# Gated linear attention with a ternary FFN: diagonal and level 0 computed in one 96-column group, two checks and a state update moved

## The edit

The diagonal and level 0 become one group of matmuls, `diag_and_pairs`. q and q2 now lie interleaved in one tile `qq`, token by token, so that for each pair of tokens three of the four columns are read: q of the first, q2 and q of the second. VectorE copies the results out in two halves of four blocks of 64, each by a copy of two columns of three under `first_mask` and a copy of the third under level 0's mask; `raise_q` and `raise_k` stand between the halves. Two of the four checks of a tile move: `look(t, 2)` behind level 3, `look(t, 3)` behind `neg_gate`. `state_out` of the last two batch rows goes ahead of the last `heads_gate`.

```diff
-        q = a_("q", [P, G, C])
-        q2 = a_("q2", [P, G, C])
+        qq = a_("qq", [P, G, C, 2])
+        q2 = qq[:, :, :, 0]
+        q = qq[:, :, :, 1]
...
-            def diag(t, first):
+            def diag_and_pairs(t, first):
                 wait_alone(pe, g_out, t * NG + 7)
+                wait_alone(pe, q_ready, t * NQ + HP)
                 if not first:
                     wait_alone(pe, o_free, t * 2)
-                for g in range(G):
-                    for c in range(NSUB):
-                        for par in range(2):
-                            last = nc.tensor.matmul(ps[sub(c), bank_d[par], g * SUB:(g + 1) * SUB],
-                                                    k[head(par), g, sub(c)], q[head(par), g, sub(c)],
-                                                    start=True, stop=True)
-                last.then_inc(diag_done, 1)
+                    wait_alone(pe, st_out, t * B)
+                for gh in range(2):
+                    for i in range(G // 2):
+                        g = gh * (G // 2) + i
+                        for c in range(NSUB):
+                            for par in range(2):
+                                cols = qq[head(par), g, sub(c), :].rearrange("p (n two) r -> p n (two r)", two=2)[:, :, 1:4]
+                                last = nc.tensor.matmul(ps[sub(c), bank_d[gh][par], i * NPAIR:(i + 1) * NPAIR],
+                                                        k[head(par), g, sub(c)], cols, start=True, stop=True)
+                last.then_inc(lev_done, 1)
...
-                diag(t, first)
-                level(t, 0, first)
+                diag_and_pairs(t, first)
...
-            def diagonal(t):
-                wait_alone(dve, diag_done, t + 1)
-                src = ps[:, bank_d[0]:bank_d[1] + 1, :].rearrange("p h (g c) -> p h g c", c=SUB)
-                msk = eye.bitcast(I32).rearrange("p (o q c) -> p o q c", o=1, q=1)
-                nc.vector.copy_predicated(att[:], msk.to_broadcast([P, 2, G, SUB]), src).then_inc(diag_out, 1)
+            def pairs_out(t, gh):
+                blocks = slice(gh * (G // 2), (gh + 1) * (G // 2))
+                b0, b1 = bank_d[gh]
+                src = ps[:, b0:b1 + 1, 0:G // 2 * NPAIR].rearrange("p h (g n r) -> p h g n r", g=G // 2, r=3)
+                dst = att[:, :, blocks, :].rearrange("p h g (n two) -> p h g n two", two=2)
+                left = first_mask.bitcast(I32).rearrange("p (u o n two) -> p u o n two", u=1, o=1, two=2)
+                right = masks[:, 0, :].bitcast(I32).rearrange("p (u o n s) -> p u o n s", u=1, o=1, s=1)
+                shape = [P, 2, G // 2, SUB // 2]
+                if gh == 0:
+                    wait_alone(dve, lev_done, t * LEVELS + 1)
+                else:
+                    wait_alone(dve, diag_out, t * 3 + 2)
+                nc.vector.copy_predicated(dst, left.to_broadcast(shape + [2]), src[:, :, :, :, 0:2]).then_inc(diag_out, 1)
+                wait_alone(dve, diag_out, t * 3 + 2 * gh + 1)
+                op = nc.vector.copy_predicated(dst[:, :, :, :, 1:2], right.to_broadcast(shape + [1]), src[:, :, :, :, 2:3])
+                op.then_inc(lev_out if gh else diag_out, 1)
+
+            def pairs(t):
+                pairs_out(t, 0)
+                dve.wait_ge(lev_done, t * LEVELS + 1)
+                raise_q(t, 0)
+                raise_k(t, 0)
+                pairs_out(t, 1)
...
             def tile(t, first=False, last=False):
-                diagonal(t)
-                level(t, 0)
+                pairs(t)
                 level(t, 1)
...
                 level(t, 3)
-                if last:
-                    look(t, 2)
-                else:
+                look(t, 2)
+                if not last:
                     x_rest(t + 1)
...
                     neg_gate(t + 1)
+                    look(t, 3)
                 state_out(t, 0)
...
                 start_q(t + 1, 0, g_next(t, 5), t * 2 + 1)
-                look(t, 2)
                 if not first:
                     finish_x1(t - 1)
-                look(t, 3)
                 start_q(t + 1, 1, g_next(t, 5), t * 2 + 2)
-                heads_gate(t, 1)
                 state_out(t, 2)
                 state_out(t, 3)
+                heads_gate(t, 1)
                 heads_sum(t, 1)
                 head_means(t)
```

More of the change, by code:

```diff
@@ L63 @@
 NCHECK = NT * LOOKS
+NPAIR = 3 * (SUB // 2)
 HALVES = ((0, B // 2), (B // 2, B))
@@ L81, in level_masks @@
             for c in range(NSUB):
-                m[c * SUB + 2 * s * block:c * SUB + 2 * s * block + s, l, col] = 1.0
+                row = c * SUB + 2 * s * block
+                if l == 0:
+                    m[row + 1, l, col] = 1.0
+                else:
+                    m[row:row + s, l, col] = 1.0
     return m
@@ L100, in build @@
         bank_s = [6, 7]
-        bank_d = (bank_x, bank_o[0])
-        bank_lev = [tuple(bank_s), bank_d] + [tuple(bank_s)] * (LEVELS - 2)
+        bank_d = ((bank_x, bank_o[0]), tuple(bank_s))
+        bank_lev = [None, bank_d[0]] + [tuple(bank_s)] * (LEVELS - 2)
         pair_1 = [0, 2, 6]
@@ L120, in build @@
         ident = cst[:, 0:P]
-        eye = cst[:, P:NCST]
+        first_mask = cst[:, P:NCST]
         stats = small[:, 0:24].rearrange("p (b s) -> p b s", b=B)
@@ L252, in build @@
         lev_out = sem("lev_out")
-        diag_done = sem("diag_done")
         diag_out = sem("diag_out")
@@ L447, in level @@
                 wait_alone(pe, q_ready, t * NQ + HP + l)
-                if l == 0:
-                    if not first:
-                        wait_alone(pe, st_out, t * B)
-                else:
-                    wait_alone(pe, k_ready, t * LEVELS + l)
-                    if l == 1:
-                        wait_alone(pe, diag_out, t + 1)
-                    else:
-                        wait_alone(pe, lev_out, t * LEVELS + (1 if l == 2 else l))
+                wait_alone(pe, k_ready, t * LEVELS + l)
+                if l == 1:
+                    wait_alone(pe, diag_out, t * 3 + 2)
+                else:
+                    wait_alone(pe, lev_out, t * LEVELS + (1 if l == 2 else l))
                 for g in range(G):
@@ L764, in evacuate @@
                 act.wait_ge(g_done, n + 1)
-                nc.scalar.activation(dst, ps[0:dst.shape[0], bank_g[j % 3], :], func, **kw).then_inc(g_out, 1)
+                src = ps[0:dst.shape[0], bank_g[j % 3], :]
+                if len(dst.shape) == 3:
+                    src = src.rearrange("p (b c) -> p b c", b=B)
+                nc.scalar.activation(dst, src, func, **kw).then_inc(g_out, 1)
             def half(hp):
@@ L776, in feature_out @@
                 elif j < 5:
-                    evacuate(n, j, q[:, half(j - 3), :].rearrange("p b c -> p (b c)"), ACT.Copy,
+                    evacuate(n, j, q[:, half(j - 3), :], ACT.Copy,
                              scale=HK ** -0.5)
@@ L1017, in start_q @@
                 dve.wait_ge(decay_ready, t + 1)
-                nc.vector.tensor_tensor(pair(q2[:], i), pair(q[:], i), pair(decay[:], i), ALU.mult).then_inc(q_ready, 1)
+                nc.vector.tensor_tensor(pair(q2, i), pair(q, i), pair(decay[:], i), ALU.mult).then_inc(q_ready, 1)
             def raise_q(t, l):
@@ L1027, in raise_q @@
                 left = total(l).rearrange("p g (n two) -> p g n two", two=2)[:, :, :, 0:1]
-                right = q2[:].rearrange("p g (n s) -> p g n s", s=2 * s)[:, :, :, s:2 * s]
+                right = q2.rearrange("p g (n s) -> p g n s", s=2 * s)[:, :, :, s:2 * s]
                 nc.vector.tensor_tensor(right, right, left.to_broadcast([P, G, n, s]), ALU.mult).then_inc(q_ready, 1)
@@ L1050, in scores_out @@
                 msk = masks[:, l, :].bitcast(I32).rearrange("p (u o n s) -> p u o n s", u=1, o=1, s=s)
[L1051 to L1054, removed]
+                wait_alone(dve, lev_out, t * LEVELS + l)
                 nc.vector.copy_predicated(dst, msk.to_broadcast([P, 2, G, n, s]), src).then_inc(lev_out, 1)
@@ L1449 @@
     consts[:, :P] = np.eye(P, dtype=np.float32)
-    consts[:, P:NCST] = np.tile(np.eye(SUB, dtype=np.float32), (NSUB, 1))
+    consts[:, P:NCST] = np.tile(np.kron(np.eye(SUB // 2, dtype=np.float32), np.array([[1, 1], [0, 0]], np.float32)), (NSUB, 1))
     consts[:, NCST:NCST + D] = a["L0_ffn_w3_s"][None, :]
```

## The computation

```python
def step(S, inp):                       # per batch row and head, over T = 1024 tokens
    qt, kt, vt, gt = inp
    S = jnp.exp(gt)[:, None] * S + kt[:, None] * vt[None, :]
    return (S, qt @ S)
# x: (4, 1024, 256); H = 4 heads, HK = 64, HV = 128
# q, k, v = x@Wq * HK**-0.5, x@Wk, x@Wv;  g = log_sigmoid(x@gk_w1@gk_w2 + gk_b) / 16
# o = scan(step); o = o * rsqrt(mean(o*o) + EPS) * rms_w;  o = (o * silu(x@Wg)) @ Wo
x = _layernorm(x + attention(x))
h = silu(x@w1.T * s1) * (x@w2.T * s2)
h = gelu(h@h1.T * sh1);  h = gelu(h@h2.T * sh2)      # 1024 x 1024 each
x = _layernorm(x + h@w3.T * s3)
```

## Where the time went without the edit

| what | value |
|---|---|
| time, median of 3 | 1045.77 us |
| the profiled execution's own time, and its span | 1043.34 us, 1041.4 us |
| TensorE matmuls busy | 1017.2 us (98%) |
| VectorE busy | 618.7 us (59%) |
| ScalarE busy | 444.1 us (43%) |
| granted TensorE clock | 0.994 |
| chain that ended last | PE 91%, issue 3%, DVE 3%, DMA 2% |
| one attention tile in the steady state, square to square of heads (186.65 to 231.44 us) | 44.8 us |

### One profiled run, no edit

The page is one execution under the profiler, slowest core; times in us unless marked ns, Lnnn a source line. Parts: engine busy times, 40 slices in busy tenths (PEclk is TensorE's granted clock), DMA queues, the critical chain, the costliest instruction groups (busy, mean ns, idle before and its releaser), DMA issues.

```text
span 1041.4 us, 23618 instructions
## 1 busy us (share of the span) xinstructions
PE 1017.2 (98%) x9464; PEld 845.8 (81%) x9464; DVE 618.7 (59%) x1182; ACT 444.1 (43%) x726; POOL 34.1 (3%) x64
## 2 busy tenths in 40 slices
PE   8899999999999889999999999999999999999997
PEld 5678888787888778888888888888888888888886
DVE  5788888878888875346346346337336436435534
ACT  5566767666576444125116115125214313313411
POOL 2011010110101000000000000000000000000000
PEclk9999999999999999999999999999999999999999
DMA  4322231322213281000000000000000000000000
GB/s 173 106 75 81 76 123 28 124 102 76 93 58 104 94 374 82 1 1 22 0 1 20 0 0 20 0 0 0 20 0 0 20 0 0 20 0 1 21 1 21
DMA packets 17094, 50.45 MB, mean 48 GB/s; under 512 B 1184, under 2 KB 9504, under 8 KB 15648
## 3 DMA queue, kind: packets, MB, share of 16 engines
q1 hardware_dynamic: 17056, 49.90, 13.6%
HBM read 45.70 MB, written 15.73 MB: 59 GB/s over the span
## 4 chain that ended last, share of the span: by engine, by line
PE 91%; issue 3%; DVE 3%; DMA 2%; ACT 0%; SPq 0%; POOL 0%; DVEq 0%; POOLq 0%; ACTq 0%
PE ps L663 56%; PE ps L407 16%; PE ps L741 5%; PE ps L461 4%; PE ps L523 2%; PE ps L558 1%; PE ps L539 1%; DMA w123r<-dw 1%; PE ps L486 1%; PE ps L473 1%; PE ps L503 1%; DMA vg<-in_w_attn 1%; PE ps L567 1%; PE ps L418 1%; DVE x L1106 0%
## 5 line engine op out<-in xcount | busy, mean ns | idle before, releaser
L952 ACT ACTIVATE hf<-ps,cst 128x512 f32<-128x512 f32 x128 | 88.3, 690 | 342.1 <-PE ps L663 342.0
L663 PE MATMUL ps<-ha_hi,wh1r 128*128 128x512 f32 x512 | 200.0, 391 | 0.0
L663 PE MATMUL ps<-ha_lo,wh1r 128*128 128x512 f32 x512 | 199.3, 389 | 0.0
L663 PE MATMUL ps<-hb_lo,wh2r 128*128 128x512 f32 x512 | 199.2, 389 | 0.0
L663 PE MATMUL ps<-hb_hi,wh2r 128*128 128x512 f32 x512 | 199.2, 389 | 0.0
L1308 DVE CAST ha_hi<-hf 128x512 fp32r<-128x512 f32 x64 | 27.3, 427 | 158.3 <-ACT hf L952 158.3
L663 PEld LDWEIGHTS ps<-ha_hi,wh1r 128*128 128x128 f32 x512 | 96.1, 188 | 22.7 <-issue 1.9
L663 PEld LDWEIGHTS ps<-hb_hi,wh2r 128*128 128x128 f32 x512 | 96.1, 188 | 20.0
L663 PEld LDWEIGHTS ps<-hb_lo,wh2r 128*128 128x128 f32 x512 | 96.1, 188 | 19.9
L663 PEld LDWEIGHTS ps<-ha_lo,wh1r 128*128 128x128 f32 x512 | 96.1, 188 | 19.5
L1308 DVE CAST hb_hi<-hf 128x512 fp32r<-128x512 f32 x64 | 31.8, 498 | 126.9 <-ACT hf L952 126.9
(11 more groups left out here) (135 smaller groups left out, 1689.4 us busy)
## 6 DMA issues: line engine op xcount, KB each, us to landing
stage<-in_ffn_w SPq DMA_DIRECT2D x32, 352.0 KB, 3.1
dw<-in_ffn_w SPq DMA_DIRECT2D x8, 1408.0 KB, 7.1
xs<-in_xT SPq DMA_DIRECT2D x8, 512.0 KB, 3.9
xtok<-in_x SPq DMA_DIRECT2D x8, 512.0 KB, 3.8
wh1r<-dw SPq DMA_DIRECT2D x1, 4096.0 KB, 12.3
wh2r<-dw SPq DMA_DIRECT2D x1, 4096.0 KB, 21.6
out<-x SPq DMA_DIRECT2D x7, 512.0 KB, 2.9
w123r<-dw SPq DMA_DIRECT2D x1, 3072.0 KB, 11.7
```

Source lines behind the costliest of these rows:

```text
L663: last = nc.tensor.matmul(dst, as_is(w[:, c, m * P:(m + 1) * P]), as_is(half[:, c, :]), start=c == 0 and half is h_hi, stop=c == n - 1 and ...
L952: nc.scalar.activation(hf[:, m % 2, :], ps[:, m % 4, :], ACT.Gelu, scale=scales[:, layer + 1, m:m + 1]).then_inc(gelu_done, 1)
```

## A guess before measuring

TensorE and VectorE were taken to bound the changed stage in turn. Merging frees 0.8 us of TensorE per tile, 6.4 us over eight; weighted, 0.5 us per tile, 4 us in all: 1045.8 - 4 = 1041.8 us, range 1036.5 to 1047.

## Timing with the edit

About level: a run takes 0.26% more time than it did.

The changed kernel takes 1048.04 us, the median of 20 runs (1046.23 to 1050.46), against 1045.65 us for the kernel before (20 runs, 1042.37 to 1049.31). The ratio is 1.0026 with a 95% interval of 1.0016 to 1.0037: slower by about 2.4 us. The profiled execution took 1047.02 us, with a span of 1045.1 us.

What follows compares the result with a forecast made beforehand.

Steps and rivals of the forecast that it cites:

- a slow read of short runs: VectorE's copies before k is ready: if short source runs are slow, the pair costs 1.95 us, twice per tile; nothing kept.
- the adverse case: Slow copies, raise of q 0.6 us longer at four-element stride; TensorE waits some 0.5 us more per tile, 1050 us; chance 0.14.

## Looking back

### Why the prediction was wrong

The forecast was 1041.8 us, 4 us faster; the kernel became 2.4 us slower. The main cause that the gain is missing: the 0.8 us that the merging frees on TensorE in each tile is not kept, since VectorE's chain (the gating of the heads, the copies of the scores, and the raises, its products that multiply decays into q2 and k) sets the tile, and in the steady state 0.04 us of it is left (44.78 to 44.74 us a tile). The main cause of the loss: in the first tile TensorE now waits 2.3 us inside a group of matmuls while the DMA engines are full, and then runs at half clock. With that tile's copy of weights from memory to memory held back the changed kernel took 1044.75 us in place of 1048.04 us, while the same edit gave the kernel before nothing (1045.22 against 1045.77 us).

- The merged group was put at 1.5 us in place of 2.3 us. It takes 1.55 us, and TensorE's busy time fell by 6.1 us of the 6.4 us foreseen. Right.
- The group was to start where the diagonal had started. It starts 0.25 us later, 3.43 us after the state products of the tile before against 3.18 us. VectorE's gating ends 3.04 us after that point in both kernels (200.24 - 197.20 and 196.79 - 193.75 us); what differs is the step from its end to the group's start, 0.39 against 0.14 us. With the moved checks and state update alone (the moves), diagonal and level 0 still two groups, the diagonal again starts 0.14 us after the gating (199.67 against 199.53 us), so the difference comes with the merging. The merged group waits for q2 ahead of the gating and for the state update behind it, in place of the gating alone. With the merging alone the state update is the last of these waits, and the group starts 0.14 us after it (204.31 against 204.17 us) with all waits in place; that points to the wait that stands behind the releasing one. It was not isolated.
- The state update now lies on this path. With the merging alone, gating first and update behind it, TensorE waited 1.19 us for the update, a tile took 45.49 us and the kernel 1053.13 us. Moving it ahead, and the checks away, only repairs what the merging breaks. The forecast weighed the moves as neutral and missed that without the merging they gain: 44.46 us a tile. The merging on top of them costs 0.28 us a tile.
- VectorE was to start its copies 0.9 us earlier. Measured from the group's start that came true: 1.73 us behind it against 2.65 us. Right, but it is the moves that give it and not the shorter work of TensorE: with the moves alone it was 1.62 us.
- The two copies ahead of the raised k were put at 1.35 us. From the start of the first to the start of the raise it is 1.44 us, so their cost was nearly right; a slow read of short runs, which the forecast feared, did not come. But the forecast set them beside the 1.32 us of the diagonal's single copy, start to end, and so put nothing for the difference. Start to start that copy took 1.21 us, and the pair costs 0.23 us more.
- The step that failed: the raises of q and k stood in the sum at their old cost (some 0.6 us each from start to start), and so level 1 was to start 0.9 us earlier; the price of the new stride of four elements stood only in the adverse case, as 0.6 us. But the cost is in every tile: the raise of q took 1.14 us in place of 0.69 us, and the raise of k starts 0.98 us after it in place of 0.6 us. With half of this raise left out level 1 came 0.47 us earlier, a tile took 44.23 us and the kernel 1044.74 us, 3.3 us less.
- Summed, VectorE starts its copies 0.92 us earlier, measured from the group's start; 0.39 us of it goes to the raise of q, 0.23 us to the second copy and 0.25 us to the later start, which leaves 0.05 us; level 1 gained 0.06 us. The fault was to give the adverse case 14% though its main term was the plain effect of the layout.
- The second step that failed: the forecast multiplied one steady tile by eight and had no term for the first. Between the start of the first tile's level 5, a group of 64 small matmuls, and its products of v and k the changed kernel loses 3.6 us against the one before. The gap in level 5 is 2.26 us of it; the rest, 1.4 us as an estimate by difference, fits the lower clock, which lasts from 43.2 to 50 us in place of 39.1 to 42.5 us. One trace does not prove this, as that of the moves alone was 3.1 us late at the third tile with a low clock and without the gap; what shows that the loss sits here are the 3.3 us that the held copy gives back in the median. The gap stood in all three traces of the merged group with the copy at its old place (1.5 to 2.3 us, after the 58th of 64 records), and not inside that group of the first tile in the four traces with diagonal and level 0 as two groups. That it is code on its way is argued, not shown, and traffic is not needed for such a gap: two of those four traces have one of 1.1 and 1.4 us in the last tile with the DMA engines idle, which code on its way does not explain by itself. Why the merged code has it in level 5 stays open.

### What to carry to other kernels

When two groups become one, write down the waits of each: the merged group starts at the latest of them, and a wait that the second half had for free becomes the start of both. When operands are laid out anew for the engine that is to be relieved, price every other engine that walks over them, at the stride that it now sees, before the saving is counted; here TensorE kept 0.06 us of 0.8 us. And look at a pipeline's first pass by itself; here it had other traffic and another clock than the steady pass that was read, and the loss arose there.

### What the runs showed of the hardware

- A VectorE product of 512 fp32 elements took 0.69 us with its q2 elements 8 bytes apart, 1.14 us at 16 bytes; 256 elements at 16 bytes took 0.68 us.
- For masked copies the target's pattern set the cost. 512 elements into every second element took 1.31 us, and 256 took 0.74 us; 512 elements from PSUM in runs of two out of three columns into contiguous targets took 0.74 us. TensorE read the interleaved q, three values of each four, at no visible cost.
- A group of 64 matmul records, each on a quarter of TensorE's array (64 by 64), took 1.14 us with 32 columns, 1.16 us with 64 and 1.55 us with 96.
- A group of matmuls without a wait inside broke for 2.26 us under DMA traffic of 300 to 350 GB/s, and was whole once a copy of 1.4 MB was held back. Like gaps, with "issue" as their releaser, stood in a group of the last tile with the DMA engines idle: 1.44 us with the moves alone and 1.11 us in the kernel before with that copy held.
